# Products of a zero tile while the tensor engine waits, in an eight-layer graph, state-space and expert network

**Profile.** One profiled execution on the slowest core, in us unless ns is written; L12 is line 12 of the kernel. 1 busy time (PEld: TensorE's weight loads), 2 busy tenths in 40 slices (PEclk: granted clock), 3 DMA queues, 4 the chain that ended last, 5 costly groups with the idle time before them and its releaser, 6 DMA issues.

```text
span 640.8 us, 7608 instructions; the slowest of 8 cores (629.1 to 640.8 us)
## 1 busy us (share of the span) xinstructions
PE 509.5 (80%) x2344; PEld 372.1 (58%) x2344; DVE 441.0 (69%) x1078; ACT 295.8 (46%) x568; POOL 203.6 (32%) x223
## 2 busy tenths in 40 slices
PE   2674879897576997438789999797885899699995
PEld 1463657664365543327567767575654677467774
DVE  2846346557536567576799979995685646999895
ACT  1164545121144555436645554673743764335552
POOL 2304124333011368540113158665511001411112
PEclk9878889558676999687999998997997999899999
DMA  6610000000170000000000022121000000000000
GB/s 153 178 45 1 1 1 2 0 0 1 44 221 0 2 0 1 1 1 1 0 2 0 2 66 66 33 67 33 1 1 1 1 1 1 2 0 18 0 2 16
DMA packets 22456, 15.39 MB, mean 24 GB/s; under 512 B 4240, under 2 KB 19344, under 8 KB 22416
## 3 DMA queue, kind: packets, MB, share of 16 engines
q1 hardware_dynamic: 22416, 14.91, 8.4%
HBM read 14.38 MB, written 0.52 MB: 23 GB/s over the span
## 4 chain that ended last, share of the span: by engine, by line
PE 29%; DVE 12%; issue 5%; ACT 2%; POOL 2%; POOLq 0%; DVEq 0%; ACTq 0%
PE bank L374 4%; PE bank L669 4%; PE bank L651 3%; DVE hl L580 3%; PE bank L670 3%; PE bank L671 3%; PE bank L652 3%; PE bank L653 3%; DVE hh L575 2%; PE bank L364 2%; DVE score L271 1%; PE bank L663 1%; DVE score L264 1%; PE bank L338 1%; PE bank L1391 1%
## 5 line engine op out<-in xcount | busy, mean ns | idle before, releaser
L497 ACT ACTIVATE m_h<-bank,m_b 128x512 f32<-128x512 f32 x144 | 99.0, 688 | 122.2 <-PE bank L653 95.5
L580 DVE TENSOR_TENSOR hl<-m_h,hh 128x512 fp32r<-128x512 f32 x128 | 117.3, 918 | 0.0
L476 POOL TENSOR_TENSOR m_acc<-m_acc,m_scaled_y 128x512 f32<-128x512 f32 x36 | 50.6, 1405 | 98.6 <-DVE m_scaled_y L566 98.0
L575 DVE CAST hh<-m_h 128x512 fp32r<-128x512 f32 x128 | 59.5, 465 | 23.5 <-ACT m_h L497 21.1
L374 PE MATMUL bank<-probT,g_wh 128*32 128x128 f32 (+1 forms) x448 | 65.9, 297 | 0.5 <-ACT probT L189 0.5
L374 PEld LDWEIGHTS bank<-probT,g_wh 128*32 128x32 f32 (+1 forms) x448 | 54.4, 161 | 8.6 <-issue 7.1
L669 PE MATMUL bank<-hh,w2h 128*128 128x512 f32 x128 | 55.2, 431 | 3.6 <-DVE hl L580 3.5
L651 PE MATMUL bank<-m_xh,w1h 128*128 128x512 f32 x128 | 56.5, 441 | 1.1 <-ACT m_h L497 1.1
L264 DVE CUSTOM_DVE_ANT_0 score<-bank,mask 128x512 f32<-128x512 f32 x56 | 38.4, 687 | 23.6 <-PE bank L338 20.6
L189 ACT COPY probT<-bank 128x512 f32<-128x512 f32 x56 | 32.7, 584 | 41.5 <-PE bank L364 41.3
L652 PE MATMUL bank<-m_xl,w1h 128*128 128x512 f32 x128 | 51.8, 405 | 0.0
(11 more groups left out here) (237 smaller groups left out, 985.6 us busy)
## 6 DMA issues: line engine op xcount, KB each, us to landing
w_raw<-in_L_ffn_W SPq DMA_DIRECT2D x32, 256.0 KB, 3.2
probT<-in_adj SPq DMA_DIRECT2D x2, 1024.0 KB, 8.2
w_tap<-in_L_ffn_conv_w SPq DMA_DIRECT2D x4, 192.0 KB, 5.4
X<-in_x SPq DMA_DIRECT2D x2, 256.0 KB, 6.2
f_w_raw<-in_L_ffn_w SPq DMA_DIRECT2D x8, 64.0 KB, 2.2
f_w<-in_L_ffn_w SPq DMA_DIRECT2D x8, 64.0 KB, 2.9
out<-X SPq DMA_DIRECT2D x2, 256.0 KB, 2.3
gwt<-in_L_gnn_Wt SPq DMA_DIRECT2D x4, 64.0 KB, 4.7
```

The source lines that it names most:

```text
L497: nc.scalar.activation(h[:, n % HB, :], ps(env.h_bank[use]), ACT.Gelu, bias=w.b1[l][:, g:g + 1]).then_inc(drained, 1)
L575: nc.vector.tensor_copy(hh[:, n % HR, :], h[:, n % HB, :]).then_inc(high_done, 1)
L580: nc.vector.tensor_tensor(hl[:, n % HR, :], h[:, n % HB, :], hh[:, n % HR, :].bitcast(F32), ALU.subtract)\
```

**Timings so far.**

| | before |
|---|---|
| time, median of 3 runs | 643.25 us (639.19 to 644.62) |
| profiled execution, span of its slowest core | 640.8 us |
| spans of its 8 cores | 629.1 to 640.8 us |
| mean granted tensor clock of the 8 cores | 0.881 (slowest core) to 0.896 |
| busy: tensor, vector, scalar, GpSimd | 509.5, 441.0, 295.8, 203.6 us |
| tensor engine's share of the chain that ended last | 29% |

**Task.**

```python
x = x + gat0(ln(x), adj) * nodemask  # attention over the adjacency, 1 head
x = x + mamba2(ln(x))          # conv over 4 taps, SSD in chunks of 128, 4 heads, gated norm, W_out @ W_lin
x = x + gat1(ln(x), adj)
x = x + moe1(ln(x))            # 8 experts, hidden 128, top 2
x = x + gat2(ln(x), adj)
x = x + moe2(ln(x))            # 8 experts, hidden 512, top 2
x = x + gat3(ln(x), adj)       # 4 heads
x = x + moe3(ln(x))            # 8 experts, hidden 512, each with its own layer-norm scale and bias
# gat: Wh = x @ W; e = leaky_relu(Wh@a1 + (Wh@a2).T); softmax(where(adj, e, -big)) @ Wh
# moe: sum over the top-2 experts e of w_e * (gelu(x @ W1[e] + b1[e]) @ W2[e] + b2[e]), all experts computed
```

**Modification.** A [128, 128] tile of bfloat16 zeros is set up by GpSimd. `Idle.fill(eng, count)` emits `count` matmuls of that tile with itself, broadcast to 512 columns, into bank 6; the results are never read. It emits them only where the program, as it is built, knows the bank to be unused (`free`, `taken`), and the fillers stand ahead of a wait. They are emitted whether the wait turns out to be long or not. Two waits are added so that the bank can be called free (for the last readers of the convolution's results and of the first experts' outputs). The counts are per layer; the last graph layer and the last experts get none.

```diff
+SPARE_BANK = 6
+IDLE_GNN = {'XT': [8, 8, 10, 0], 'ROWS': [2, 2, 2, 0], 'Z': [6, 4, 4, 0], 'WH': [1, 1, 1, 0], 'TRANS': [6, 4, 4, 0], 'BACK': [2, 2, 2, 0]}
+IDLE_MAMBA = {'XT': 12, 'conv': 8, 'products': 4, 'gated': 3, 'project': 3}
+IDLE_MOE = {'XT': [14, 10, 0], 'LOGITS': [3, 3, 0], 'OUT': [10]}
...
+class Idle:
+    def __init__(self, nc, env):
+        self.nc, self.env, self.is_free, self.started = nc, env, True, False
+    def free(self):
+        self.is_free = True
+    def taken(self):
+        self.is_free = False
+    def fill(self, eng, count):
+        if count and self.is_free:
+            if not self.started:
+                self.started = True
+                eng.wait_ge(self.env.ident_done, 1)
+            for _ in range(count):
+                self.nc.tensor.matmul(self.env.ps(SPARE_BANK)[:, :], self.env.zero_tile[:, :],
+                                      self.env.zero_tile[:, :].unsqueeze(1).to_broadcast([P, N // P, P]), start=True, stop=True)
...
         if k == XT:
+            env.idle.fill(eng, IDLE_GNN["XT"][l])
             eng.wait_ge(xn_ready, i + 1)
...
         # the same ahead of ROWS, WH, BACK and of the first tile of Z and of TRANS
...
         if k == A:
+            env.idle.fill(eng, IDLE_MOE["XT"][l])
             eng.wait_ge(xn_ready, i + 1)
...
             y_n = i * E + e
+            env.idle.taken()
...
         if k == A + 1:
+            env.idle.fill(eng, IDLE_MOE["LOGITS"][l])
...
         if k == steps(l) - 1:
+            if l == 0 and b == B - 1:
+                eng.wait_ge(y_scaled, B * E - 1)
+                env.idle.free()
+                env.idle.fill(eng, IDLE_MOE["OUT"][l])
             eng.wait_ge(added, (i + 1) * E)
...
         def transposes(b):
+            if b == 0:
+                env.idle.fill(pe, IDLE_MAMBA["XT"])
             pe.wait_ge(xn_ready, b + 1)
...
             if c == 0:                              # conv
+                if b > 0:
+                    pe.wait_ge(f_read, b * FU)
+                    env.idle.free()
+                env.idle.fill(pe, IDLE_MAMBA["conv"])
+                env.idle.taken()
                 pe.wait_ge(x_split, b + 1)
...
         def chunk_products(n, b, r):
+            if n == 1:
+                pe.wait_ge(f_read, B * FU)
+                env.idle.free()
+            env.idle.fill(pe, IDLE_MAMBA["products"])
             pe.wait_ge(mix_ready, n + 1)
...
         def transpose_gated(n, s):
+            env.idle.fill(pe, IDLE_MAMBA["gated"])
             pe.wait_ge(gated_ready, n + 1)
...
         def project(n, s):
+            env.idle.fill(pe, IDLE_MAMBA["project"])
             pe.wait_ge(gT_copied, n + 1)
```

More of the change, by code:

```diff
@@ L331, in pe @@
             if h == 0 and r == 0:
+                env.idle.fill(eng, IDLE_GNN["Z"][l])
                 eng.wait_ge(sides_ready, i + 1)
@@ L349, in pe @@
         if k == ROWS:
+            env.idle.fill(eng, IDLE_GNN["ROWS"][l])
             eng.wait_ge(xT_copied, i + 1)
@@ L352, in pe @@
         if k == WH:
+            env.idle.fill(eng, IDLE_GNN["WH"][l])
             eng.wait_ge(rows_split, 2 * i + 2)
@@ L360, in pe @@
             n = before + h * R + r
+            if h == 0 and r == 0:
+                env.idle.fill(eng, IDLE_GNN["TRANS"][l])
             eng.wait_ge(prob_ready, n + 1)
@@ L377, in pe @@
         if last(l, k, BACK):
+            env.idle.fill(eng, IDLE_GNN["BACK"][l])
             eng.wait_ge(outT_copied, i + 1)
@@ L1505, in build @@
         env.X = sb("X", [P, B * N])
+        env.zero_tile, env.idle = sb("zero_tile", [P, P], BF16), Idle(nc, env)
         env.mask = sb("mask", [P, B, R * N], BF16)
@@ L1604, in _ @@
             nc.gpsimd.memset(env.zeros[:, :], 0.0)
+            nc.gpsimd.memset(env.zero_tile[:, :], 0.0)
             nc.gpsimd.memset(env.ident[:, :], 0.0).then_inc(env.ident_zero, 1)
```

**Predicted.** The change was taken to act only where the tensor engine waits with bank 6 unused, up to about 300 us; that engine paces the state-space layer. 643 less 3 less 11 gives about 629 us, range 617 to 643.

**After the run.** Slower: a run takes 1.5% more time than it did.

| | before | after |
|---|---|---|
| time, median (4 runs each) | 641.48 us (639.19 to 644.62) | 648.82 us (647.33 to 650.53) |
| ratio | | 1.0147 (95% interval 1.0107 to 1.0186) |
| span of the slowest core, profiled execution | 640.8 us | 646.7 us |
| spans of the 8 cores | 629.1 to 640.8 us | 633.0 to 646.7 us |
| mean granted clock of the 8 cores | 0.881 to 0.896 | 0.930 to 0.953 |

What follows compares the result with a forecast made beforehand.

Steps and rivals of the forecast that it cites:

- the sum: Whole kernel: 643 us less 3 for the state-space layer less 11 for the graph layers, about 629 us.
- The costliest stretch is the state-space layer: State-space layer: tensor engine busy 28.61 of 30 us, sets the pace at the low clock; net gain 3 us.
- The forecast step of 8.3 to 8.8 us: State-space layer: slow step falls from 9.74 us to this with ten zero products; four slow steps win some 4 us.
- The steps that were fast already: State-space layer: steps already at the full clock lose 1 to 2 us to the zero products.
- What follows such a wait is the gain: Graph layers and expert heads: some 40 us of half-clock work would shrink by about 18, leaving 10 to 12.
- Mostly longer than they, so they cost little: Graph layers: fillers of 0.5 to 3.2 us stand before waits of 3.8 to 7.9 us, so cost little.
- The price of a zero product: State-space steps: 0.23 us each at the full clock, so ten per step take about 2.3 us.
- The strongest way to the other side: Clock falls anyway, fillers at half speed (0.46 us each, 4.6 a step): about 660 us; slower by over 1%: 0.09.

**Why the prediction was wrong.**

Forecast were 629 us and a chance of 0.68 of faster by over 1%; measured were 648.82 us against 641.48.

- **The main cause is a wait that the sum did not contain; this is the step that failed.** The prediction counted as costs only the zero products. It put the waits that the change adds at nothing, without a reason. One of them, for the last reader of the convolution and z results ahead of the second chunk's products, is there so that bank 6 can take zero products. It holds the tensor engine for 3.21 us, and the clock falls: on core 1 it is 0.55 from 104 to 118 us. Added alone to a kernel with the early zero products, it took the time from 635.61 to 642.93 us; with it moved one chunk later in the whole change, where it never holds, and the ten zero products between the two places gone with it, the ratio went from 1.0147 to 1.0000 of the kernel before. That is the whole loss. Of the three places where the change adds a wait, only this one held the engine. The trace of before had the number: that read starts at 108.97 us, and the products it now holds back had started at 106.31.
- **"The costliest stretch is the state-space layer", at 0.50 for 30 us: read from one core.** The page is of the slowest core (6), at 0.50 from 120 to 136 us. In the same execution cores 0 and 5 had 0.52 there, and the five others 0.95 to 1.00. The windows of all cores before the change show it:

```profile
core 4: us, PE busy (x) PEld busy (x) DVE busy (x) ACT busy (x) POOL busy (x), PEclk, DMA share, GB/s
...
120.00:136.00 16.00, 14.34 (x89) 10.37 (x89) 12.53 (x38) 5.29 (x15) 8.90 (x15) 1.00 0.00 0
...
core 6: us, PE busy (x) PEld busy (x) DVE busy (x) ACT busy (x) POOL busy (x), PEclk, DMA share, GB/s
...
120.00:136.00 16.00, 15.07 (x52) 10.46 (x52) 8.07 (x23) 3.65 (x10) 6.03 (x10) 0.50 0.00 0
```

  From the second chunk's products to the last's the median core took 40.9 us before and 42.1 after: it had few slow steps to win back, and ten zero products a step were added. The forecast step of 8.3 to 8.8 us was too dear (7.1 us on core 1 after, from 119.60 to 126.73), but what it was compared with, 9.74 us, was a step of the slow cores. The steps that were fast already lost more than the 1 to 2 us allowed for them: on core 1 three went from 5.66, 5.34 and 5.66 us to 7.12, 6.50 and 7.12, which is 4.1 us. With that wait moved away the zero products in the steps seem to pay a little, 1.0000 against 1.0054 without them, with intervals that overlap, as the slowest core is then 2.5 us behind the median one and not 6.8 (637.7 and 635.2 us, against 642.6 and 635.8).
- **"What follows such a wait is the gain", 10 to 12 us over the graph layers: right for the early part, wrong for the rest.** In the first graph layer and ahead of the convolutions the median core gained 5.1 us by 96 us, and a kernel with those zero products alone had a ratio of 0.9931. There several short fills stand among short waits. The longest idle stretch left between 30 and 46 us is 0.39 to 2.27 us, by core. Core 2 went in the window from 34 to 46 us from this, before,

```profile
34.00:46.00 12.00, 10.22 (x58) 9.32 (x58) 5.70 (x18) 6.80 (x18) 0.00 (x0) 0.64 0.07 17
```

  to this, after:

```profile
34.00:46.00 12.00, 10.35 (x84) 9.24 (x85) 6.16 (x22) 8.01 (x21) 0.00 (x0) 1.00 0.24 58
```

  Cores 0 and 1 rose less there, from 0.75 and 0.73 to 0.86.

  In the second and third graph layer and the expert heads the change lost 3.6 us instead (from the second layer's first transposes to about 310 us: 158.7 before, 162.3 after), and 2.3 us more ahead of these transposes, where eight zero products run and the engine had nothing to wait for (5.5 us in place of 3.2 from the last chunk's products on). The waits that the prediction compared its fills with, 3.8 to 7.9 us, are the longest of each kind; of the four kinds that occur more than once the means are 3.5, 3.3, 1.4 and 1.3 us. "Mostly longer than they, so they cost little" was true of the long waits and missed the point: 2 us of zero products in a wait of 7 leave 5 of idle engine, the clock falls in those, and the zero products behind it, where no wait is left, run at the low level ahead of real work (four took 1.7 us of core 6 in the kernel with the wait moved, 164.13 to 165.83 us). A kernel with that wait moved and without the zero products at two places where no wait is left took 161.1 us for the stretch. With four fills made about as long as their waits it took 155.9 us, and the ratio to the kernel before went from 0.9953 to 0.9869. The Trainium skill, in "TensorE: Matmul & The Clock Gate", Part 1, says that the throttled state is the default and that activity releases it. By that rule a wait left idle for long gives the low level back, and the trace agrees: with 5.24 us left idle the four transposes behind the wait took 1.11 us, with 0.49 left 0.66 us.
- **The price of a zero product was right.** 0.23 us was taken; 30 of them in one wait took 6.65 us, 0.22 each, at the full level. The Trainium skill, in "TensorE: Matmul & The Clock Gate", Part 1, gives starts 215.7 ns apart for back-to-back products of 512 columns at 2.4 GHz, and the trace agrees (median 0.216 us between starts at the full level, 0.427 at the low one). What was missing is that some are paid at the low level.
- **The strongest way to the other side was the wrong one.** It had the clock low all the same, and zero products at half speed in the steps. The mean clock of the cores rose from 0.88 to 0.90 before to 0.93 to 0.95 after, and in the chunk steps behind 118 us it was 0.97 to 1.00; most of the time was lost in the new wait. Zero products did run at half speed there and behind the long waits of the graph layers: a fifth of the intervals from one to the next, over all cores, are at the low level (336 of 1681).

The account, in parts of the time before: the early zero products -0.7%, the wait with the ten zero products at it +1.5%, those in the graph layers and expert heads about +0.9% (2.3 and 3.6 of 641 us, from the traces). Together these add up to +1.7%, against +1.5% measured, which leaves little for those in the chunk steps; their size is within the intervals, and so not shown. What stays open: behind 310 us, where no instruction of the tensor engine changed, the difference of the medians is 2.9 us (321.2 after against 318.3). Taken core by core the median is 320.2 against 318.3 us, and in the six other kernels it is 318.3 to 320.2, so this looks like the spread between executions.

**What to carry to other kernels.**

Filling a wait to hold the clock pays only if the filler leaves little of it idle (here 2.1 us left did no harm, and 4.6 us did), and each filler where no wait is left is paid in full, at the low clock if the one before it was too short. Whatever makes room for the filler (a bank called free, a semaphore waited for) is a dependency of its own: look up when its last reader finishes before placing it, as one chunk later the same line cost nothing. And where the clock differs from core to core, read the windows of all cores: the page shows the slowest one, whose low clock may be the exception.

**What the runs showed of the hardware that was not expected.**

- After an idle stretch of a few us, a busy engine doesn't always get its clock back soon. In the kernel with the early zero products and the bare wait, four cores ran their chunk steps at 1.00 from 118 to 134 us, and four at 0.50. Core 0 was one of the first; core 1, at 0.50 while busy for 15.08 of 16 us, ended 11.4 us after it. In the kernel before, core 6 had 0.50 for 28.61 busy us of 30.
- With zero products of 512 columns between such steps, and the same wait ahead of them, none of the eight cores stayed low: after the change the clock was 0.97 to 1.00 from 118 to 136 us on every core, though on cores 0, 1 and 2 it had been 0.66 to 0.83 from 98 to 118 us.
- What a fill left idle of its wait went with the level behind it, alike on all eight cores after the change: four transposes took 1.11 to 1.12 us behind 5.24 and behind 6.31 us of idle engine, and 0.65 to 0.66 us behind 2.12 us. Behind 4.59 us they took 0.92 to 1.12 us. The idle stretch is not all of it: ahead of the third graph layer, behind 2.24 us, four transposes took 0.66 us after the change, and 1.11 to 1.12 us in the kernel without the zero products at the two places named above.
- A mean granted clock of 0.93 to 0.95 in place of 0.88 to 0.90 came with a longer time. The clock is no measure of the gain.
